# Eight-core decoder layer: a one-product weight mean, a score product placed earlier and one load placed earlier

### What is the reference?

```python
x = x + layernorm(attention(layernorm(x), Wq, Wk, Wv, Wo))
x = x + layernorm(ffn(layernorm(x), gate_wq, gate_scale, up_wq, up_scale, down_wq, down_scale))

# attention: q, k, v = x @ W.T; rope on q and k
logits = einsum('bhqd,bhkd->bhqk', q, k) * scale       # masked causally
out = softmax(logits) @ v @ Wo.T
# ffn
h = silu(x @ gate.T) * (x @ up.T)
out = h @ down.T
```

### What was edited?

Three edits. First, VectorE adds the four chunks of the key/value weights (chunks 0 and 1, chunks 2 and 3, then both sums, in the space of `q_rot`), and one product with the matrix of 1/512 takes the place of four; two more products of zeros go ahead of it. Second, the first score product of group 2 moves from behind the first shifted product of group 0 to ahead of it, behind the turned maxima of group 0, where two products of zeros stood. Third, the load of transposed tile 5 is issued ahead of the load of plain tile 6.

```diff
--- before.py
+++ after.py
@@ -104,12 +104,12 @@
     def root(*rows):
         pool.extend(("LN", SLOT[t]) for t in rows)
 
-    pe += [("WARM", 10, TURNED[1]), ("WMEAN",), ("PJ", 0), ("PJ", 1), ("PJ", 2), ("XT",), ("PJ", 3), ("KT", 0), ("PJ", OWN), ("KT", 1), ("PJ", 4),
+    pe += [("WARM", 12, TURNED[1]), ("WMEAN",), ("PJ", 0), ("PJ", 1), ("PJ", 2), ("XT",), ("PJ", 3), ("KT", 0), ("PJ", OWN), ("KT", 1), ("PJ", 4),
            ("KT", 2), ("PJ", 5), ("QT", 0), ("KT", 3), ("QT", 1), ("PJ", 6), ("KT", 4), ("PJ", 7)]
     act += [("TABLE",), ("V", 0), ("KH", 0), ("XC",), ("KH", 1), ("KE", 0), ("V", 1), ("V", 2), ("KH", 2), ("V", 3), ("KE", 1), ("KH", 3), ("QH", 0), ("QH", 1),
             ("KE", 2), ("V", 4), ("QE", 0, 1), ("KE", 3), ("QE", 1, 1), ("KH", 4), ("V", 5), ("QE", 0, 0), ("QE", 3, 1), ("KH", 5), ("KH", 6),
             ("V", 6), ("KE", 4), ("QE", 3, 0), ("KE", 5), ("KH", 7), ("KE", 6), ("V", 7), ("KE", 7)]
-    dve += [("WC", k) for k in range(HT)]
+    dve += [("WSUM",)] + [("WC", k) for k in range(HT)]
     statistics(0)
     mean(0)
     dve.append(("KM", 0))
@@ -180,7 +180,7 @@
     act += looks[:2]
     maxima(0)
     pool.append(("MP", 0))
-    pe.append(("WARM", 2, TURNED[1]))
+    score(2, 3)
     pool += [("MP", 1), ("WO_SPLIT", 0)]
     for g in range(NKV):
         first_unit = (lambda b: values(0, b)) if g == CG else (lambda b: None)
@@ -189,7 +189,8 @@
         if g == CG:
             act += looks[2:3]
             dve += dve_looks[:1]
-        score(g + 2, 3)
+        if g:
+            score(g + 2, 3)
         first_unit(1)
         shifted(g, 1)
         if g == CG:
@@ -366,7 +367,7 @@
         stats_ready, mean_ready = sem("stats_ready"), sem("mean_ready")
         rstd_ready, xn_ready = sem("rstd_ready"), sem("xn_ready")
         xt_done, own_T_ready, proj_done = sem("xt_done"), sem("own_T_ready"), sem("proj_done")
-        w_mean_done, wkv_ready = sem("w_mean_done"), sem("wkv_ready")
+        w_sum_ready, w_mean_done, wkv_ready = sem("w_sum_ready"), sem("w_mean_done"), sem("wkv_ready")
         wo_hi_ready, wo_lo_ready = sem("wo_hi_ready"), sem("wo_lo_ready")
         v_ready, kmul_ready, krot_ready, khi_ready, klo_ready = (sem("v_ready"), sem("kmul_ready"), sem("krot_ready"), sem("khi_ready"),
                                                                  sem("klo_ready"))
@@ -448,6 +449,10 @@
 
         def x2T_half(parts, half):
             return parts[:, 2 * half:2 * half + 2].rearrange("p k q -> p (k q)")
+
+        def w_sum(half):
+
+            return q_half(q_rot, half)
 
         def rows_of(odd):
 
@@ -506,9 +511,9 @@
             load_x(1, 2, 3, 4)
             load(rope_q_sb[:], rope_q, rope_q_loaded)
             load_turned(4)
-            load_x(5, 6)
+            load_x(5)
             load_turned(5)
-            load_x(7)
+            load_x(6, 7)
             load_turned(6, 7)
             load(mask_sb[:, S - 2 * P:S], mask_s, masks_loaded)
             load(late_raw[:], late_key, masks_loaded)
@@ -756,6 +761,13 @@
                 elif kind == "XN":
                     dve.wait_ge(mean_ready, SLOT[OWN] + 1)
                     nc.vector.tensor_scalar(x2[:], x2[:], mv[:, SLOT[OWN], 0:1], None, ALU.subtract).then_inc(xn_ready, 1)
+                elif kind == "WSUM":
+
+                    for half in range(2):
+                        dve.wait_ge(wkv_loaded[half], 16)
+                        nc.vector.tensor_tensor(w_sum(half), wkv_raw[:, 2 * half], wkv_raw[:, 2 * half + 1], ALU.add).then_inc(w_sum_ready, 1)
+                    dve.wait_ge(w_sum_ready, 2)
+                    nc.vector.tensor_tensor(w_sum(0), w_sum(0), w_sum(1), ALU.add).then_inc(w_sum_ready, 1)
                 elif kind == "WC":
 
                     k = item[1]
@@ -1004,11 +1016,8 @@
                     keep_clock(item[1], item[2])
                 elif kind == "WMEAN":
                     pe.wait_ge(const_ready, 2)
-                    for k in range(HT):
-                        if k % (HT // 2) == 0:
-                            pe.wait_ge(wkv_loaded[k // (HT // 2)], 16)
-                        op = mm(bank[MEAN_BANK][:, 0:2 * KW], mean_w[:], wkv_raw[:, k], k == 0, k == HT - 1)
-                    op.then_inc(w_mean_done, 1)
+                    pe.wait_ge(w_sum_ready, 3)
+                    mm(bank[MEAN_BANK][:, 0:2 * KW], mean_w[:], w_sum(0), True, True).then_inc(w_mean_done, 1)
                 elif kind == "XT":
                     pe.wait_ge(ident_loaded, 16)
                     pe.wait_ge(xn_ready, 1)
```

### Where does the old version spend its time?

One profiled execution on the slowest core, in us unless ns is written; L12 is line 12 of the kernel. 1 busy time (PEld: TensorE's weight loads), 2 busy tenths in 40 slices (PEclk: granted clock), 3 DMA queues, 4 the chain that ended last, 5 costly groups with the idle time before them and its releaser, 6 DMA issues.

```text
span 114.5 us, 1877 instructions; the slowest of 8 cores (113.0 to 114.5 us)
## 1 busy us (share of the span) xinstructions
PE 100.6 (88%) x614; PEld 70.6 (62%) x614; DVE 79.6 (70%) x186; ACT 60.8 (53%) x116; POOL 33.4 (29%) x68
## 2 busy tenths in 40 slices
PE   6979999869987899999999989979978999999900
PEld 2458862759855367778364856435725888898600
DVE  5037628966799969999997999965186245647372
ACT  5000405664988669988778999688901213223100
POOL 7903405884463163577400300000010400000020
PEclk9999999999999999999999999999999999999995
DMA  1899899999999999999999600000000000000002
GB/s 57 214 304 315 285 282 318 305 375 378 315 315 324 312 329 333 279 305 293 336 323 361 246 10 0 6 0 0 0 0 3 0 0 6 0 0 0 6 0 92
DMA packets 5194, 20.11 MB, mean 176 GB/s; under 512 B 832, under 2 KB 1600, under 8 KB 4288
## 3 DMA queue, kind: packets, MB, share of 16 engines
q0 software_dynamic: 720, 11.01, 29.6%
q1 hardware_dynamic: 4464, 8.97, 25.7%
HBM read 19.72 MB, written 0.26 MB: 174 GB/s over the span
## 4 chain that ended last, share of the span: by engine, by line
PE 59%; DMA 11%; SPq 9%; ACT 8%; issue 6%; DVE 3%; POOL 2%; DVEq 0%; ACTq 0%
PE bank L973 37%; PE score L973 17%; DMA xT<-x_t 11%; SPq L484 9%; PE score L989 3%; ACT prob L678 2%; PE bank L989 2%; ACT kT L647 1%; DVE stats L734 1%; POOL rstd L546 1%; ACT qT L665 1%; ACT qT L670 1%; ACT v_sb L641 1%; ACT k_st L654 1%; ACT o_sb L682 1%
## 5 line engine op out<-in xcount | busy, mean ns | idle before, releaser
L802 DVE CUSTOM_DVE_ANT_0 score<-score,mask_sb 128x512 f32<-128x512 f32 (+3 forms) x32 | 25.6, 853 | 2.6 <-PE score L973 2.5
L678 ACT ACTIVATE prob<-bank 128x512 f32<-128x512 f32 (+2 forms) x40 | 20.4, 559 | 5.0 <-PE bank L973 3.8
L546 POOL TENSOR_TENSOR rstd<-mv,expo 128x1 f32<-128x1 f32 x12 | 7.2, 597 | 52.2 <-DVE mv L741 52.1
L973 PE MATMUL bank<-qT,kT 128*128 128x512 f32 (+3 forms) x64 | 16.8, 331 | 1.1 <-ACT prob L678 0.3
L973 PE MATMUL bank<-wkv,xT 128*128 128x256 f32 x64 | 15.1, 384 | 2.0 <-DMA xT<-x_t 1.4
L973 PE MATMUL score<-kT,qT 128*128 128x512 f32 (+1 forms) x48 | 15.3, 400 | 1.0 <-ACT kT L647 0.7
L973 PEld LDWEIGHTS bank<-qT,kT 128*128 128x128 f32 x64 | 10.6, 188 | 6.3 <-ACT prob L678 2.9
L973 PEld LDWEIGHTS bank<-wkv,xT 128*128 128x128 f32 x64 | 11.7, 190 | 4.2 <-DMA xT<-x_t 1.8
L973 PE MATMUL bank<-no_data 128*128 128x512 bf16 x35 | 11.2, 452 | 1.5 <-POOL no_data L557 1.1
L691 ACT ACTIVATE looked<-w_gu_first 128x1024 bf16<-128x1024 f32 x10 | 10.5, 1054 | 0.2
L973 PE MATMUL bank<-prob,v_sb 128*32 128x448 f32 (+7 forms) x128 | 9.2, 411 | 0.0
(11 more groups left out here) (123 smaller groups left out, 174.6 us busy)
## 6 DMA issues: line engine op xcount, KB each, us to landing
w_gu_first<-ffn_gu POOLq DMA_DIRECT2D x3, 2048.0 KB, 19.8
w_down<-ffn_down POOLq DMA_DIRECT2D x1, 3584.0 KB, 32.6
xT<-x_t SPq DMA_DIRECT2D x8, 256.0 KB, 8.8
x_sb<-x SPq DMA_DIRECT2D x8, 256.0 KB, 11.3
wq_raw<-w_q SPq DMA_DIRECT2D x1, 1024.0 KB, 10.1
wo_raw<-wo SPq DMA_DIRECT2D x1, 1024.0 KB, 14.9
w_gu_last<-ffn_gu POOLq DMA_DIRECT2D x1, 1024.0 KB, 23.9
gate_sc<-gate_scale SPq DMA_DIRECT2D x1, 896.0 KB, 22.4
```

The lines of the kernel that those rows point to most:

```text
L546: nc.gpsimd.tensor_tensor(rstd[:, slot:slot + 1], mv[:, slot, 1:2], expo[:], ALU.pow).then_inc(rstd_ready, 1)
L678: nc.scalar.activation(prob[:, g % CG, PROB_AT[b]:PROB_AT[b + 1]], bank[SHIFTED[turn % 3]][:, ST_FIRST[b]:ST_FIRST[b] + ST_WIDTH[b]], ACT. ...
L802: op = nc.vector.tensor_tensor_reduce(sc, sc, mask_sb[:, S - width:S], 1.0, -3 * BIG, ALU.add, ALU.max, rowmax[:, g, qb:qb + 1])
L973: return nc.tensor.matmul(o, l, r, start=start, stop=stop)
```

### How fast was the old version?

| | |
|---|---|
| timed executions, us | 125.55, 116.32, 125.64 |
| profiled execution, us | 116.37 |
| its span on the slowest core (core 6), us | 114.5 |
| spans of the eight cores, us | 113.0 to 114.5 |
| TensorE products busy | 100.6 us (88%) |
| VectorE busy | 79.6 us (70%) |
| ScalarE busy | 60.8 us (53%) |
| GpSimd busy | 33.4 us (29%) |
| granted TensorE clock, share of full speed | 0.987 |
| HBM read | 19.72 MB |

### Faster or slower?

Run time went up by 7.9%.

The kernel after the change takes 125.0 us, the median of six executions (124.67 to 125.38). Beside them the kernel before took 125.55, 116.32, 125.64, 115.92, 115.69 and 125.71 us. Against its three executions near 116 us the ratio is 1.079, with a 95% interval of 1.075 to 1.083: slower by 8%.

What follows compares the result with a forecast made beforehand. Loads were to set the pace to about 24 us, then tile hand-overs between engines, with TensorE and VectorE nearly full from about 40 to 64 us. Gains of 0.7 + 0.4 = 1.1 us off 116.3 us gave 115.2 us, range 114.4 to 116.4.

Steps and rivals of the forecast that it cites:

- the weight mean should give nothing: Start of the kernel, weight mean by sums: no gain, with the first projection starting up to 0.2 us later.
- the delay dies out: First projections: the delay of up to 0.2 us is lost because TensorE waits for tile 4's load at 21.04 us.
- The load: Projection of tile 5 at 24.50 us: transposed tile 5 loaded earlier removes waiting, 0.6 to 0.8 us reaching the attention loop.
- The score product: Attention loop, first score product of group 2 at 40.92 us: moved ahead into a hole, it saves TensorE's 0.4 us.
- Later waits for weight loads have about 1.5 us of slack: Weight loads after the edits: about 1.5 us of slack, so little of the 1.1 us gain is lost.
- The rival named: Moved score product's buffer wait delays the first shifted product and later x tiles hold up statistics: 117.3 us; no separate chance.

### Why was the prediction wrong?

The forecast was 115.2 us, a gain of 1.1 us, with 0.04 for slower by over 2%. The kernel takes 125.0 us, 8% more than the 115.9 us of the kernel before at full clock.

**The main cause is the granted clock, brought by the new start of the program.** With the weight mean taken by three additions on VectorE and one product on TensorE, one or more pairs of cores were granted 0.81 of the clock from about 12 us to the end in 37 of 41 executions of five kernels that had that edit: the whole change, and variants that moved only the load, only the score product or neither, or had more products of zeros. Such cores span about 123 us in place of 113 us, and the slowest core makes the time. Without that edit, on the same chip and in the first series, the kernel before was so in 6 of 27 executions (three of them told by their time alone), and the kernel with only the moved score product and load in 2 of 6. In one series on one chip it was 21 of 22 with the edit and 0 of 10 in the kernel before. With the edit kept but four products put ahead of it again, unread, with ten products of zeros in place of twelve, 0 of 12 executions had a lowered pair, and 2 of 11 where these four multiplied zeros of four bytes. One of the five counts is low by itself: the weight mean alone was lowered in 3 of 6 executions, beside 3 of 11 of the kernel before in that series. But the kernel with the score product moved besides runs the same instructions up to about 38 us, long after the fall, and was lowered in 8 of 8. This points to what TensorE does ahead of about 8 us, and away from the additions, which all of these kernels kept.

**What stays open.** The runs with the four products put back were on two other chips, where the kernel before was lowered in 2 of 39 executions, and the change as it is was not run there. That these products protect is therefore supported and not fully shown; that the edit brings the lowered clock is shown by kernels side by side on one chip. How it does is open. Idle time is not it: with 18 products of zeros in place of 12, seven of eight cores had no idle time ahead of the product on the sums and one had 0.36 us, and 7 of 8 executions were still lowered. Nor is it when the projections begin: at 8.3 us on the median core of that kernel, and at 8.2 us with only the score product and the load moved, where 2 of 6 were lowered. Nor must the products meet real numbers, as far as the 2 of 11 go. What the lowered kernels have in common is that ahead of the projections TensorE runs only two-byte products of zeros and two instructions on the sums, where the others run eight or more four-byte instructions from about 5 us. Whether their type, their number or the time of the first one counts was not tried.

The Trainium skill, "TensorE: Matmul & The Clock Gate", section "Seeing it yourself", describes a current limiter that takes a whole die to 13/16 of the clock once three of its cores run dense matmuls, and adds that operands of zeros do not trip it. The level agrees with the 0.81 of these windows. Two things differ, and here the measurement decides: in many executions one pair of cores fell while the other pair of its die kept full clock, and in 58 of 66 executions of the kernel before no core fell, though TensorE was 88% busy in its profile. That the fall seen here is this limiter is likely by its level and not shown.

**The step that failed: "the weight mean should give nothing".** This was said of the weight mean by sums. As a delay it was forecast well: on core 6 the first subtraction came 0.17 us later (7.61 for 7.44 us), and the first projection too, where up to 0.2 us was said. The step priced the edit by the chain of waits alone and said that the delay dies out. It put the clock at nothing without a reason. The two executions of the kernel before at 125.6 us had been set aside as something that happens to any program; how often it happens depended on the program: 0 of 12 executions in two of the kernels run here, 8 of 66 in the kernel before, 13 of 13 in the changed one. Two effects on the clock followed the edit: 0.81 on pairs from 12 us, which is 10 us of span; and half clock for 3 to 7 us on single cores after idle time of TensorE. With the weight mean alone the executions without a lowered pair took 0.6% longer (0.1 to 1.1%): the two in which cores had a mean clock of 0.96 took 117.1 and 117.3 us, the third 116.0 us.

**The load was sized wrongly.** It was to give 0.6 to 0.8 us. The wait for transposed tile 5 was read on the slowest core alone, where it was 1.03 us. On the eight cores of the kernel before it ran from nothing to 1.19 us, and the projection of tile 5 started at 23.4 us in the median. With only load and score product moved it started at 23.0 us, and the first score product came at 30.7 for 31.1 us: 0.4 us. In the whole change with the four products over the chunks put back it was 23.1 us, beside 23.2 us in a kernel with the old load order on that chip. So the gain is 0.4 us or less. No core waited for tile 5 any more with only load and score product moved, but the projection of tile 4 ahead of it already started 0.5 us later, at 20.8 for 20.3 us in the median; why was not traced.

**The score product was sized about right, and lost later.** It was to give 0.4 us. From the turned maxima of group 0 to the first shifted product of group 1 there were 4.60 us before, and 4.14 us in the whole change with the four products put back (medians of eight cores): 0.46 us. Some of this reached the span of most cores: those of no lowered pair span 113.1 to 113.2 us for 113.6 us. It did not reach the time, which came out at 1.001 (0.997 to 1.004) of the kernel before and, with only load and score product moved, at 1.003 (0.998 to 1.008). The time is that of the slowest core: in 4 of the 12 executions with the four products put back one core had a mean clock of 0.97, and they took 116.3 to 116.8 us.

**"Later waits for weight loads have about 1.5 us of slack" was wrong where it mattered.** No row stood behind this figure. The loads, 20 MB, keep the DMA engines busy up to about 64 us before and after the load and the score product are moved. ScalarE passes over the first feed-forward weights ahead of the turned maxima. Five of eight cores already waited up to 1.31 us for them before; with load and score product moved all eight did, for 0.98 to 2.18 us, and the first pass began at 36.5 us in the median, where it was 36.0 us. On one of them the first shifted product then waited 0.89 us, with no products of zeros left to fill the time, and the core got half the clock from 40.3 to 43.7 us. Two of the eight cores did, and span 114.7 and 115.1 us.

**The rival named was the wrong one.** It was a buffer wait of the moved score product, at 117.3 us. At full clock the moved product ran at 38.64 us, just behind the turned maxima (38.14 us, 0.40 us long), and from these to the first shifted product there were 1.12 us before and after. The forecast had also taken the wrong maxima for the ones that free the buffer. It named those that start at 39.67 us in the kernel before; the buffer is free when the maxima ahead of them have ended, at about that time. No rival spoke of the clock, though two of three timed executions of the kernel before lay at 125.6 us, which showed that this kernel stands close to such a fall.

### What carries over to other kernels?

When timed executions of a kernel on all cores form two groups 8% apart, take the second group as part of the forecast: an edit that changes what TensorE does in the first microseconds may decide which group the kernel falls in, and that can outweigh every microsecond on the chain of waits. Products whose result looks replaceable, or is not read, may still matter to the clock, so compare the granted clock of every core in several executions and not in one profile. Read a wait on all cores before pricing it, and ask of every engine that gets ahead which load it will wait for next.

### What did the hardware show that was not expected?

- The lowered clock came in pairs of cores (0 and 1, 2 and 3, and so on), at 12 to 13 us in the windows shown, at 0.81 of full speed, and held to the end. One to three of the four pairs were lowered in one execution of the whole change, in no fixed place.
- Eighteen two-byte products of zeros ahead of the weight mean kept TensorE at 1.00 up to 12 us and did not keep a pair from 0.81 after it. The Trainium skill, on the same page and section as above, says that operands of zeros do not trip the limiter; here zeros came first and real data after, and the fall followed the real data.
- Half clock (1.2 GHz) followed short idle times of TensorE: on one core from about 7.3 to 14 us, where TensorE had stood for 2.03 us ahead of the product on the sums, and on another from 40.3 to 43.7 us, where it had stood for 0.89 us at 39 us and been busy for 2.07 us between 36.9 and 40.3 us. A third core, busy for 1.85 us in that same stretch, kept full clock.
